# Feed-forward's end to the second attention: batch order, step functions in place of scans, keys' transfers by POOL

**Profiler page.** One profiled execution on the slowest core, in us unless ns is written; L12 is line 12 of the kernel. 1 busy time (PEld: TensorE's weight loads), 2 busy tenths in 40 slices (PEclk: granted clock), 3 DMA queues, 4 the chain that ended last, 5 costly groups with the idle time before them and its releaser, 6 DMA issues.

```text
span 410.4 us, 6694 instructions
## 1 busy us (share of the span) xinstructions
PE 338.1 (82%) x2333; PEld 213.3 (52%) x2333; DVE 317.7 (77%) x883; ACT 208.3 (51%) x380; POOL 113.7 (28%) x84
## 2 busy tenths in 40 slices
PE   8979875972432753999999999997769899999996
PEld 3423453651202321676666756664554445555996
DVE  5898886797589779899999999986951867555664
ACT  4677535554340332888787877784254344432000
POOL 5600002330000022666657576570013111100000
PEclk9999999897555585999999999999557999999999
DMA  8200000000000188980000000000000000000001
GB/s 244 78 1 2 0 2 0 1 2 2 0 0 0 39 161 171 149 251 3 0 3 1 2 2 2 2 2 1 2 0 0 0 2 1 0 2 0 2 2 51
DMA packets 10935, 12.11 MB, mean 30 GB/s; under 512 B 1580, under 2 KB 9751, under 8 KB 10519
## 3 DMA queue, kind: packets, MB, share of 16 engines
q1 hardware_dynamic: 10247, 10.68, 10.7%
q0 software_dynamic: 224, 0.79, 1.1%
q10 hardware_dynamic: 432, 0.23, 0.2%
HBM read 9.59 MB, written 2.10 MB: 28 GB/s over the span
## 4 chain that ended last, share of the span: by engine, by line
PE 65%; DVE 23%; ACT 7%; issue 3%; DMA 1%; POOL 1%; DVEq 0%; ACTq 0%
PE psum L740 14%; PE psum L641 14%; PE psum L753 7%; PE psum L656 7%; PE psum L631 4%; PE psum L404 2%; PE psum L722 2%; PE psum L601 2%; PE psum L415 2%; PE psum L361 2%; PE psum L434 2%; DVE y L1111 2%; ACT big L972 1%; DVE stats L1094 1%; PE psum L762 1%
## 5 line engine op out<-in xcount | busy, mean ns | idle before, releaser
L1071 POOL TENSOR_SCALAR ring<-ring,tmax 128x512 f32<-128x512 f32 x48 | 74.8, 1566 | 51.5 <-DVE tmax L1387 51.5
L1387 DVE CUSTOM_DVE_ANT_0 ring<-psum,const 128x512 f32<-128x512 f32 x128 | 80.6, 686 | 3.8 <-PE psum L631 3.8
L972 ACT ACTIVATE big<-psum 128x512 f32<-128x512 f32 x128 | 69.3, 593 | 15.5 <-PE psum L641 14.1
L641 PE MATMUL psum<-const,ring 128*128 128x128 f32 x512 | 67.6, 282 | 0.0
L641 PEld LDWEIGHTS psum<-const,ring 128*128 128x128 f32 x512 | 56.3, 143 | 14.2 <-issue 9.8
L740 PE MATMUL psum<-big,arena 128*128 128x512 f32 x128 | 60.3, 609 | 1.8 <-DVE big L1458 1.8
L1020 ACT ACTIVATE sg<-psum 128x512 f32<-128x512 f32 x32 | 19.1, 597 | 40.0 <-PE psum L740 38.9
L740 PEld LDWEIGHTS psum<-big,arena 128*128 128x128 f32 x128 | 23.3, 195 | 23.6 <-issue 23.5
L805 ACT ACTIVATE big<-psum 128x512 f32<-128x512 f32 (+3 forms) x34 | 21.7, 642 | 20.1 <-PE psum L570 8.7
L656 PE MATMUL psum<-big,vpad 128*32 128x256 f32 x512 | 30.9, 382 | 0.5 <-ACT big L972 0.5
L964 ACT ACTIVATE ring<-ring,tmax 128x512 f32<-128x512 f32 x32 | 23.1, 722 | 16.3 <-DVE tmax L1387 16.3
(11 more groups left out here) (242 smaller groups left out, 552.5 us busy)
## 6 DMA issues: line engine op xcount, KB each, us to landing
arena<-in_w SPq DMA_DIRECT2D x2, 1024.0 KB, 14.9
qk_parts<-arena SPq DMA_DIRECT2D x12, 128.0 KB, 5.4
big<-qk_parts SPq DMA_DIRECT2D x6, 192.0 KB
big<-qk_parts SPq DMA_DIRECT2D x6, 128.0 KB
x<-in_x SPq DMA_DIRECT2D x2, 256.0 KB, 3.5
out_x<-x SPq DMA_DIRECT2D x2, 256.0 KB, 2.3
const<-in_const SPq DMA_DIRECT2D x1, 486.5 KB
wqkv<-in_wqkv SPq DMA_DIRECT2D x2, 192.0 KB, 4.0
```

Source lines behind the costliest of these rows:

```text
L641: last = pe.transpose(bank[4 + i % 3][:, k * P:(k + 1) * P], tw[:, i % 8, k * P:(k + 1) * P], ident)
L972: act.activation(pT[:, pair % 2, i % 2, :, (j // 2) * P:(j // 2 + 1) * P], bank[4 + i % 3].rearrange("p (k n) -> p k n", k=4), ACT.Exp, sc ...
L1071: pool.tensor_scalar(tw[:, i % 8, :], tw[:, i % 8, :], tmax[:, i % 8:i % 8 + 1], None, ALU.subtract).then_inc(s["shifted_pool"], 1)
L1387: dve.tensor_tensor_reduce(out=tw[:, i % 8, :], in0=bank[i % 4], in1=cst("dist")[:, at:at + S], scale=1.0, scalar=-3.0e38, op0=ALU.mult, o ...
```

**Old kernel.**

| What | us |
|---|---|
| median of three runs | 411.12 |
| the profiled execution, its own time | 412.21 |
| its span in the profile | 410.4 |
| PE busy | 338.1 (82%) |
| VectorE (DVE) busy | 317.7 (77%) |
| ScalarE (ACT) busy | 208.3 (51%) |
| GpSimd (POOL) busy | 113.7 (28%) |

**Computes.**

```python
x = x + L0_attn(layernorm(x))          # random features
x = x + L0_xattn(ctx, layernorm(x))    # 8 heads on 77 context rows
x = x + L0_ffn(layernorm(x))
x = x + L1_attn(layernorm(x))
x = x + L1_xattn(layernorm(x), ctx, patch_lens)
x = x + L1_moe(layernorm(x))           # 8 experts, 512 tokens each

def L0_ffn(x):                         # quant: round(v / scale), scale by one maximum
    xq = quant(x, sigmoid(clip_x) * max(abs(x)) / 127)
    h = silu(xq @ quant_rows(w_gate).T) * (xq @ quant_rows(w_up).T)
    return quant(h, sigmoid(clip_down) * max(abs(h)) / 127) @ quant_rows(w_down).T

def L1_attn(x):                        # 16 heads of 8
    s = softmax((q @ k.T) * 128 ** -0.5 * abs(i - j) / 512)
    return layernorm_affine(s @ v)

def L1_xattn(x, ctx, patch_lens):
    h = rmsnorm(x, g_res) @ W_in.T + b_in
    patch = rmsnorm(ctx, g_init)[..., :128]
    depool = decayed_running_sum(patch)            # over the 77 patches
    bidx = cumsum(patch_lens) - 1
    mask = zeros(512); mask[bidx] = 1              # a negative index counts from the end
    plug = clip(cumsum(mask) - 1, 0, 76)           # the patch that each token takes
    return depool[plug] + h
```

**Change tried.** The feed-forward's second batch is quantised in pieces, with the last one on ScalarE, and the first batch's down products, norm, q and k go ahead of the second batch's. The one-hot choice is made from step functions: POOL makes, for each of the 77 patches, a row that is 1 from that patch's boundary on, a product with ones on TensorE adds the rows, and one VectorE operation for each batch compares the sum; no scan is left. The patches' scaling goes to POOL, and ScalarE makes the sums of squares for it earlier, between the first attention and the cross attention. SP stores and loads the first batch's queries, POOL the first batch's keys, in four runs a tensor where the last hold one or two terms; the second batch's stores wait for the first batch's loads. Small loads share semaphores, the clip factors' exponential is moved, and three activations whose output nobody reads load ScalarE's tables ahead.

The diff is cut to its core; `...` marks what is left out.

```diff
-TERM_RUNS = ((5, 1), (3, 2), (0, 3))
+TERM_RUNS = (((5, 1, 0), (3, 2, 1), (0, 2, 1), (2, 1, 2)), ((5, 1, 0), (3, 2, 1), (1, 2, 1), (0, 1, 2)))
+NRUN = 4
...
-            first, n = run
-            for m in range(n):
-                queue.wait_ge(parts_stored[b][m], 2 * 16)
+            first, n, newest = run
+            for m in range(newest + 1):
+                if (b, w) == HEADS_BY_POOL:
+                    queue.wait_ge(keys0_stored[m], 16)
+                else:
+                    queue.wait_ge(parts_stored[b][m], 16 if b == 0 else 32)
             for par in range(2):
                 at = 64 * par + DH8 * first
-                lo = 0 if w == 0 else 3 - n
+                lo = first % 3 if w == 0 and first < 3 else 0 if w == 0 else 3 - n if first >= 3 else first
                 queue.dma_start(heads[at:at + DH8 * n, b, w].rearrange("p h n -> p (h n)"),
                                 parts_dram[b, w, par, lo:lo + n].rearrange("m d h n -> (m d) (h n)")).then_inc(done, 16)
+        def store_part(queue, b, w, n):
+            queue.wait_ge((s["part1_ready"], s["part2_ready"], s["part3_ready"])[n], 2 * b + w + 1)
+            queue.dma_start(parts_dram[b, w, :, n if w == 0 else 2 - n].rearrange("a d h n -> (d h) a n"),
+                            part[:, w, n, b * S:(b + 1) * S]).then_inc(keys0_stored[n] if (b, w) == HEADS_BY_POOL else parts_stored[b][n], 16)
...
+            for n in range(3):
+                store_part(sp, 0, 0, n)
+            for run in TERM_RUNS[0]:
+                load_run(sp, 0, 0, run, heads_loaded[0])
+            sp.wait_ge(heads_loaded[0], 2 * NRUN * 16)
+            sp.wait_ge(heads0_by_pool, 2 * NRUN * 16)
+            for n in range(3):
+                for w in range(2):
+                    store_part(sp, 1, w, n)
+            for k in range(NRUN):
+                for w in range(2):
+                    load_run(sp, 1, w, TERM_RUNS[w][k], heads_loaded[1])
...
+                if u == 3:
+                    pe.wait_ge(s["len_ready"], 1)
+                    pe.matmul(bank[1][0:SC, 0:B], lhsT=cst("tri", SC)[:, 0:SC], rhs=lens_f[:, :], start=True, stop=True)
+                    pe.matmul(bank[1][0:SC, B:nb], lhsT=cst("ones", SC)[:, 0:SC], rhs=trilens, start=True, stop=True).then_inc(s["cs_psum"], 1)
...
+            pe.wait_ge(s["upd_ready"], 1)
+            pe.matmul(bank[4][0:SC, 0:B * D], lhsT=cst("lmat", SC), rhs=upd[:, :, :], start=True, stop=True).then_inc(s["dep_psum"], 1)
+            pe.wait_ge(s["step_ready"], 2)
+            for b in range(B):
+                pe.matmul(bank[6 + b][0:SC, :], lhsT=ones_bf[:, :], rhs=step[:, b, :], start=True, stop=True).then_inc(s["cum_psum"], 1)
+            def down_products(b):
                 pe.wait_ge(s["hq_ready"], b + 1)
+                if b:
+                    pe.wait_ge(s["dep_ready"], 1)
...
                 last.then_inc(s["down_psum"], 1)
...
+            pe.wait_ge(loaded["wqkv1"], 144)
+            down_products(0)
+            project_q1(0)
+            down_products(1)
+            pe.wait_ge(s["onehot_ready"], 2)
+            project_v1(0)
+            project_q1(1)
+            project_v1(1)
             pe.wait_ge(s["vpad_ready"], 4)
...
-            pe.wait_ge(s["cnt_read"], 2)
+            pe.wait_ge(s["resid1_ready"], 4)
...
-            act.wait_ge(loaded["lens"], 32)
-            act.activation(clipe[:, :], clips[:, :], ACT.Exp, scale=-1.0).then_inc(s["clip_exp"], 1)
...
             act.wait_ge(s["nsq_ready"], NT)
+            act.wait_ge(loaded["const_b"], 48)
+            act.activation(clipe[:, :], clips[:, :], ACT.Exp, scale=-1.0).then_inc(s["clip_exp"], 1)
             act.activation(fscale[:, :, :], nsq[:, :, :], ACT.Exp, scale=-0.5).then_inc(s["fexp_ready"], 1)
...
+            act.wait_ge(loaded["ctx"], 64)
+            for b in range(B):
+                last = act.activation(csq[:, :], ctx_sb[:, b, :], ACT.Square, accum_out=csum[:, b:b + 1])
+                link(last)
+            act.activation(csum[:, :], csum[:, :], ACT.Sqrt, scale=1.0 / CTX, bias=cst("eps", SC)).then_inc(s["csq_ready"], 1)
...
+            act.activation(unread[:, 0:2], clips[:, :], ACT.Silu)
...
+            act.activation(unread[:, 2:4], clips[:, :], ACT.Sqrt)
+            act.wait_ge(s["dep_psum"], 1)
+            copy(depool[:, :, :], bank[4][0:SC, 0:B * D].rearrange("p (b d) -> p b d", b=B)).then_inc(s["dep_ready"], 1)
+            def quantised(c):
+                last = act.activation(hq[:, c, S:2 * S], hf[:, c, S:2 * S], ACT.Identity, bias=cst("unmagic"))
+                if c == NFC - 1:
+                    last.then_inc(s["hq_ready"], 1)
...
+            deviation(3, 0)
+            act.wait_ge(s["rounded_ready"], 1)
+            quantised(0)
+            quantised(1)
+            copy_yT(3, 0)
+            quantised(2)
+            first_parts(0)
+            second_parts(0)
+            deviation(3, 1)
+            act.activation(unread[:, 4:6], clips[:, :], ACT.Exp)
+            copy_yT(3, 1)
+            first_parts(1)
+            second_parts(1)
...
+                if t == 1:
+                    pool.wait_ge(loaded["wqkv1"], 144)
+                    for b in range(B):
+                        pool.tensor_scalar(upd[:, b, :], ctx_sb[:, b, 0:D], csum[:, b:b + 1], BCOEF, ALU.mult, ALU.mult)
+                    link(pool.tensor_scalar(win[:, :], win[:, :], gres[:, 0:1], None, ALU.mult))
+                elif t == 2:
+                    pool.tensor_tensor(upd[:, :, :], upd[:, :, :], ginit[:, :].unsqueeze(1).to_broadcast([SC, B, D]),
+                                       ALU.mult).then_inc(s["upd_ready"], 1)
+            pool.wait_ge(s["ends_ready"], 1)
+            link(pool.tensor_scalar(wraps, ends, 0.0, float(S), ALU.is_le, ALU.mult))
+            link(pool.tensor_tensor(ends, ends, wraps, ALU.add))
+            pool.tensor_scalar(valid, ends[:, 0:B], 1.0, None, ALU.is_ge)
+            pool.tensor_scalar(begin, ends[:, 0:B], -1.0, None, ALU.add)
+            for b in range(B):
+                last = pool.tensor_scalar(same[:, b, :], ends[:, B + SC * b:B + SC * (b + 1)], ends[:, b:b + 1], None, ALU.is_equal)
+            link(last)
+            pool.tensor_tensor(same, same, cst("tri", SC)[:, 0:SC].unsqueeze(1).to_broadcast([SC, B, SC]),
+                               ALU.mult).then_inc(s["same_ready"], 1)
+            pool.wait_ge(loaded["wqkv1"], 144)
+            pool.wait_ge(s["times_ready"], 1)
+            link(pool.tensor_scalar(times, times, 1.0, None, ALU.is_equal))
+            link(pool.tensor_tensor(valid, valid, times, ALU.mult))
+            for b in range(B):
+                pool.tensor_scalar(step[:, b, :], cst("iota_l", SC), begin[:, b:b + 1], valid[:, b:b + 1], ALU.is_ge,
+                                   ALU.mult).then_inc(s["step_ready"], 1)
+            for n in range(3):
+                store_part(pool, 0, 1, n)
+            for run in TERM_RUNS[1]:
+                load_run(pool, 0, 1, run, heads0_by_pool)
+            for w in range(2):
+                pool.wait_ge(s["part2_ready"], 2 + w + 1)
+                pool.tensor_tensor(part[:, w, 2, S:2 * S], resid[:, w, S:2 * S], part[:, w, 1, S:2 * S],
+                                   ALU.subtract).then_inc(s["part3_ready"], 1)
...
+                    dve.wait_ge(s["csq_ready"], 1)
+                    dve.reciprocal(csum[:, :], csum[:, :])
...
+            dve.wait_ge(loaded["const_b"], 48)
+            link(dve.tensor_copy(lens_f[:, :], lens_i[:, :]))
+            for b in range(B):
+                last = dve.tensor_scalar(trilens[:, b, :], cst("tri", SC)[:, 0:SC], lens_f[:, b:b + 1], None, ALU.mult)
+            last.then_inc(s["len_ready"], 1)
+            dve.tensor_copy(ones_bf[:, :], cst("ones", SC)[:, 0:SC])
...
+                if u == 1:
+                    dve.wait_ge(s["cs_psum"], 1)
+                    dve.tensor_copy(ends, bank[1][0:SC, 0:nb]).then_inc(s["ends_ready"], 1)
+                elif u == 5:
+                    dve.wait_ge(s["same_ready"], 1)
+                    dve.tensor_reduce(times, same, AX.X, ALU.add).then_inc(s["times_ready"], 1)
...
+            quantise(hq[:, :, 0:S], hf[:, :, 0:S], act_sc[:, 1, 1:2]).then_inc(s["hq_ready"], 1)
+            h1 = hf[:, :, S:2 * S]
+            link(dve.tensor_scalar(h1, h1, act_sc[:, 1, 1:2], QMAX, ALU.mult, ALU.min))
+            def add_down(b):
                 dve.wait_ge(s["down_psum"], b + 1)
                 ts_ = tmp[:, TB * b:TB * (b + 1), :]
                 xs = x[:, TB * b:TB * (b + 1), :]
...
+            def residual(b, w):
+                h = slice(b * S, (b + 1) * S)
+                dve.wait_ge(s["part1_ready"], 2 * b + w + 1)
+                dve.tensor_tensor(resid[:, w, h], bank[2 + 2 * b + w], part[:, w, 0, h], ALU.subtract).then_inc(s["resid1_ready"], 1)
+            def third_part(w):
+                dve.wait_ge(s["part2_ready"], w + 1)
```

(89 more changed lines are left out.)

84 lines of the change are left out of this document (25 added, 59 removed).

**Forecast.** VectorE's computing, not the transfers, was to bound the first scores, near 154.3 instead of 159.5 us. The sum 5.2 + 1.3 - 1.0 - 1.6 - 0.6 = 3.3 us gave 407.8 us, range 404.5 to 410.8 us.

**Effect.** The changed kernel takes 415.17 us, the median of five runs, and the kernel before 411.12 us beside it. By the ratio the change is slower by about 3 us. The profiled execution has a span of 413.4 us, against 410.4 us before.

The account below looks back on a forecast made before the run.

Parts of the forecast that it names:

- Both paths have to move: Before the second attention: transfers release scores at 158.76 us, VectorE's scans end at 159.58; removing scans alone gives under 1 us.
- The transfers: Queries' and keys' transfers before the second attention's first scores: estimated to end at 150 to 152 us.
- the losses from ahead: Before the second attention: table load 1.0 us, squares and root 1.6 us, small VectorE operations 0.6 us; Silu returns 1.28 us.
- The second batch's stores: Before the second attention: no longer running among the first batch's loads, so transfers end at 150 to 152 us.
- POOL's queue: POOL's operations hold down products, its slower key-transfer issue delays first scores to 159 us: 413.5 us; slower by over 0.5%: 0.10.
- The earlier stages: Ahead of the second attention: exponential's table load, context's squares and root, early Silu load, small VectorE operations: +1.3, -1.0, -1.6, -0.6 us.
- the sum: Whole kernel: 5.2 us gained at VectorE's first scores, + 1.3 - 1.0 - 1.6 - 0.6 = 3.3 us gained.
- The exponential's table load: On ScalarE, between the squares and their exponential: 1.28 us, formerly hidden early on, about 1.0 us lost.
- The squares: Context's squares and root, about 1.5 us, ahead of the first softmax exponential, where ScalarE was already late: 1.6 us lost.
- The early Silu table load: Silu's table loaded ahead of its use: gives back 1.28 us.
- the two small operations among the gate products: Two small VectorE operations among the gate products: take some 0.6 us.
- The first batch ahead of the second: Before the second attention: first batch's parts near 141 us, second batch's residual and values' copy done at 153.6 us.

**Why the prediction was wrong.**

The forecast was 407.8 us, and 415.17 us was measured, slower than before by 3 us. The main cause is the transfers of the first batch's queries and keys, which still release the first scores: computing was ready for them at 156.94 us, earlier than the first scores of before (158.76 us), and then waited 4.8 us for the last load. From the first store to the first scores it is 21.0 us, against 19.9 us before. With every load made of 16 rows, so that all DMA engines stayed busy to the end, it was 18.1 us and the kernel took 412.35 us. The second cause is work that was moved to places ahead of this stage where it is waited for, 1.0, 1.3 and 0.8 us by the traces; with these three moves put right the kernel took 411.48 us. With both it took 408.08 us. That this is near the forecast is chance: it is another kernel, and its scores still wait 2.1 us for the transfers, which the forecast had ending first.

**Both paths have to move: right.** The forecast said that the scans and the transfers end within 1 us of each other and that taking the scans away alone gives under 1 us. After the change computing is ready for the first scores at 156.94 us, and they start at 161.76 us, when the last load has landed.

**The transfers: the step that failed.** It was estimated that they would end at 150 to 152 us, 9 to 11 us after the first batch's parts (forecast near 141 us), since the second batch's stores no longer run among the first batch's loads. They ended at 161.6 us, 17.1 us after the parts (144.56 us). On VectorE the first scores were forecast near 154.3 us, or 156.2 us with the losses from ahead, and came at 162.37 us; 4.8 of these 6.2 us are the wait for the transfers. The forecast had no term for how the rows of the loads fall on the DMA engines. A load of one term has only 8 rows of 8 KB, and the changed kernel had 16 rows under way at a time until 154 us but only 8 from 155 to 159 us, with the busy share of the DMA engines at 1.01 and then at 0.45 to 0.56. With all loads on SP it was the same: a share of 1.05 until 152 us and of 0.46 at 158 to 160 us, at 8 to 9 GB/s for each busy engine at either time. Sixteen loads, eight of 8 rows and eight of 16, fit an account of 16 rows on half of the engines and 8 on the others: about 16 us for the first half at 1 us a row, and 17.2 us were measured from the first load's issue to the first scores. When the terms were ordered so that every load had 16 rows, 12 on each engine by this account, 16 rows were under way until 155 us, and the way from the first store to the scores fell from 21.0 to 18.1 us.

The Trainium skill, "DMA: Bandwidth & Descriptors", section "Why a DMA increments its semaphore by 16 and not by 1", states that a transfer runs on the largest number of engines, at most 16, that divides the slowest dimension of both its sides, with an exception for some transfers that POOL issues. By that rule 8 rows run on 8 engines, 16 on 16 and 24 on 12, and the trace agrees: 8 rows under way when loads of 8 rows are left, 16 with loads of 16 rows, and 12 for 6.9 us with a last load of 24 rows. Which engine moved which row is not in the trace.

The change cut the last load of 24 rows into one of 16 and one of 8; when it was put back to 24 the kernel took 412.75 us, 1.8 us under the change by the ratios. At 1 us a row this gain does not come out: if the loads of 8 rows all fall on the same engines, these have 16 rows with either cut. But a row did not always take 1 us. In the changed kernel it took 1.04 us on average with 14 or more under way and 0.72 us with 9 or fewer, and with the last load put back it took 0.84 us with 10 to 13. So a row was faster while fewer were under way, and the count of rows alone is too simple; what sets the time of a row stays open. By time alone this kernel and the one with even loads (412.35 us) can't be told apart.

**The second batch's stores: their price was too high.** They were the only reason given for the earlier end. In the kernel before, 644 of their 1 KB pieces started ahead of the first scores, and these took 31.7 us of engine time, 2.0 us for 16 engines. With the last load put back to 24 rows and these stores still held back, the way from the first store to the first scores was 19.05 us, against 19.86 us before. Taking them out of the way alone was not tried.

**POOL's queue: not the cause.** It was named as the strongest way to a slower kernel, and its 413.5 us was, by chance, a near guess of the time; with the keys' transfers on SP the kernel took 414.65 us, and the last load landed at 162.9 us. The Trainium skill, "DMA: Bandwidth & Descriptors", section "Issuing engines are not separate DMA queues", says that transfers run on the same 16 engines whoever starts them. The run agrees: 131 GB/s at full share with SP alone, as with SP and POOL. The other half of that way, that POOL's operations hold the down products, came just short of happening: the two step functions took 5.12 us and ended at 129.16 us, as the quantisation did (129.17 us).

**The earlier stages: named, with the sum near, and one wait left out.** At the turn of the hidden values' maxima the kernel was 2.63 us late, where the sum had 1.9 us. The exponential's table load cost about 1.0 us, as forecast: from the last copy ahead of it on ScalarE to the first Sin it was 5.36 us, and 4.36 us with the load put back. The first Sin came only 0.60 us later than before because that copy came 0.38 us earlier. The squares cost 1.26 us at the first exponential, not 1.6 us. The early Silu table load gave back 1.28 us, exactly as read. The stretch with the two small operations among the gate products was 0.24 us longer, not 0.6 us. Not in the sum was TensorE's clock: before it was granted at 1.00 (2.4 GHz) until 70 us and at 0.52 to 0.63 from 70 to 74 us, after at 0.50 (1.2 GHz) from 60 to 66 us and again from 72 to 76 us, which by difference accounts for 0.8 us at the first exponential and about 1.0 us behind it. Ahead of the first fall TensorE was busy for 0.55 us from 56 to 58 us and for 1.42 us from 58 to 60 us. That this loss belongs to the change is not shown: in two other executions of the same program up to there, with the same busy times, the clock stayed at 1.00 from 60 to 64 us, and the hidden values' maxima turned 1.4 and 1.6 us late. Left out were the two products that add the step functions. They took 1.07 us at the granted clock of 0.50, ahead of the down products, when the quantised values were already there; with them behind the first batch's down products, the way from that turn to the products of q and k fell from 14.64 to 13.85 us. With the table load hidden again, the squares in ScalarE's idle slots inside the norm and the two products moved so, the products of q and k came 4.56 us earlier, part of it by the clock, and the kernel took 411.48 us.

**The first batch ahead of the second: right, also in size.** Without the delays from ahead the forecast had the first batch's parts ready near 141 us and all computing for the first scores at 153.6 us. They were ready at 144.56 and 156.94 us, with 2.63 us of delay from ahead and 0.8 us for the two products: 141.1 and 153.5 us without them. None of it reached the end, because the transfers took it back.

**What to carry to other kernels.**

When a stage waits for transfers, count the rows that the busiest DMA engine gets, not only the bytes: a small last load is not a short one if it uses half of the engines, and the busy share in the stretch before the landing tells it at a glance. Work that is taken off the path has to be put where the engine that gets it is idle and nobody waits behind it; three moves of 0.8 to 1.3 us each cost some 3 us here. When the engine that a wait names ends last, move its work to another and measure before calling it the cause.

**What the hardware showed that was not expected.**

- Loads of 8 KB rows into single partitions ran at 8.2 GB/s for each DMA engine (131 GB/s at a share of about 1.0) while 16 rows were under way, and at about 11 GB/s for each busy engine with 8 under way (86 GB/s at 0.49). A stretch of 2 us with hardly anything but stores in pieces of 1 KB by SP and 4 KB by POOL reached 254 GB/s at 0.77, which is 20.6 GB/s for each.
- POOL took 2.56 us for each 77x512 operation with two steps, two scalars a row and bfloat16 output, against 1.56 us for a 128x512 subtraction with one scalar in float32.
- TensorE's granted clock from 60 to 64 us was 0.50 in the changed kernel's profiled execution and with the keys' transfers on SP, and 1.00 with the loads in three runs a tensor and with loads of 16 rows; all four are the same program up to there. At the turn of the norm's maxima these lie at 107.28 and 107.40 us, and at 106.28 and 106.07 us: 1.0 to 1.3 us that come or go with the execution.
- The same stores and loads on SP took 22.11 us from the first store to the first scores in one kernel and 20.26 us in another. With eight rows under way a row took 0.89 us in the one and 0.69 us in the other; nothing in the traces explains it.
